# First attention: batches written out, operands made two batches ahead, row sums from the exponentials

## The edit

The loop over pairs of batches is gone, and every batch is written out. All eight x tiles have buffers of their own and are loaded at the start from one queue, the constants from ScalarE's queue, each with a semaphore. The operands q and k are made two batches ahead of their use in the normalizations, between the score tiles. The sum of a normalized row is the sum of its exponentials times its reciprocal, taken on VectorE; ScalarE's scaled copy of the probabilities is gone. In the first normalization gamma, the factor and beta are folded into two operations that take a scalar per row. In the third one the mean is taken as zero and the variance as var / (var + eps) of the second; GpSimd works out its factor (var * rstd * rstd + eps) ** -0.5, and ScalarE multiplies x1 by it.

```diff
+    CHAIN = 4
...
-        attsum = sb("attsum", [P, 2, NT])
-        probs = sb("probs", [P, 2, NT, L])
-        att = sb("att", [P, 2, L])
+        attsum = sb("attsum", [P, NT])
+        probs = sb("probs", [P, NT, L])
         h = sb("h", [P, NT, P])
         h2 = sb("h2", [P, NT, P])
-        x1 = sb("x1", [P, 2, NT, P])
-        z1 = sb("z1", [P, 2, NT, P])
+        x1 = sb("x1", [P, NB, NT, P])
+        z1 = sb("z1", [P, NB, NT, P])
...
+            for n in range(NB):
+                sp.dma_start(x[:, n, :, :], x_in[n].rearrange("(t p) d -> p t d", p=P)).then_inc(x_loaded[n], 16)
+            for n in range(NB):
+                sp.wait_ge(x1_ready, n + 1)
+                sp.dma_start(x1_out[n], x1[:, n, :, :]).then_inc(stored, 16)
+                sp.wait_ge(z1_ready, n + 1)
+                sp.dma_start(z1_out[n], z1[:, n, :, :]).then_inc(stored, 16)
+            sp.wait_ge(stored, 32 * NB)
...
+            def find_factor(n):
+                s = n % 2
+                chain = Chain(pool, factor_chain, n, 3)
+                if n >= 2:
+                    pool.wait_ge(z1_ready, n - 1)
+                pool.wait_ge(norm2.rstd_ready, n + 1)
+                chain.step(pool.tensor_tensor(factor[:, s, :], norm2.rstd[:, :], norm2.rstd[:, :], ALU.mult))
+                chain.step(pool.tensor_tensor(factor[:, s, :], factor[:, s, :], norm2.mv[:, :, 1], ALU.mult))
+                chain.step(pool.tensor_tensor(factor[:, s, :], factor[:, s, :], norm2.consts[:, 0, :], ALU.add))
+                pool.tensor_tensor(factor[:, s, :], factor[:, s, :], norm2.consts[:, 1, :], ALU.pow)\
+                    .then_inc(factor_ready, 1)
+                chain.done()
+            AHEAD = 3
             norm.constants(pool)
-            pool.wait_ge(consts, 96)
-            add_bfc(0, 0, 1)
-            add_beta(0, 0)
-            steps(step, pool)
+            norm2.constants(pool)
+            pool.wait_ge(bfc_loaded, 16)
+            pool.wait_ge(bet_loaded, 16)
+            for n in range(AHEAD):
+                add_bfc(n)
+                add_beta(n)
+            for n in range(NB):
+                norm.root(pool, n + 1)
+                norm2.root(pool, n + 1)
+                find_factor(n)
+                if n + AHEAD < NB:
+                    add_bfc(n + AHEAD)
+                    add_beta(n + AHEAD)
...
+            def transpose(n):
+                pe.wait_ge(x_loaded[n], 16)
+                if n >= 1:
+                    pe.wait_ge(vsum_sb, n)
                 for t in range(NT):
-                    last = pe.transpose(ps[0][:, t * P:(t + 1) * P], x[:, s, t, :], ident[:, :])
+                    last = pe.transpose(ps_xT[:, t * P:(t + 1) * P], x[:, n, t, :], ident[:, :])
                 last.then_inc(xT_ps, 1)
+            def queries(n):
                 pe.wait_ge(xT_sb, n + 1)
-                pe.matmul(ps[1][:, :], wqkv[:, 0, :], xT[:, :], start=True, stop=True).then_inc(qk_ps, 1)
-                pe.matmul(ps[2][:, :], wqkv[:, 1, :], xT[:, :], start=True, stop=True).then_inc(qk_ps, 1)
-            def step(it, s, ahead):
-                n = 2 * it + s
+                if n >= 1:
+                    pe.wait_ge(q_sb, n)
+                pe.matmul(ps_q[:, :], wqkv[:, 0, :], xT[:, :], start=True, stop=True).then_inc(q_ps, 1)
+            def keys(n):
+                if n >= 1:
+                    pe.wait_ge(k_sb, n)
+                pe.matmul(ps_k[:, :], wqkv[:, 1, :], xT[:, :], start=True, stop=True).then_inc(k_ps, 1)
+            def value_sum(n):
+                pe.matmul(ps_xT[:, 0:1], wqkv[:, 2, :], xsum[:, n % 2:n % 2 + 1], start=True, stop=True).then_inc(v_ps, 1)
+            def output_row(n):
+                pe.wait_ge(vsum_sb, n + 1)
+                if n >= 1:
+                    pe.wait_ge(chain_s, CHAIN * (n - 1) + 2)
+                pe.matmul(ps_fc[:, 0:P], vsum[:, :], wfc[:, :], start=True, stop=True).then_inc(fc_ps, 1)
+            def scores(n, i):
                 pe.wait_ge(q_sb, n + 1)
                 pe.wait_ge(k_sb, n + 1)
-                for i in range(NT):
-                    pe.wait_ge(p_sb, NT * n + i + 1)
-                    pe.matmul(ps[4 + i][:, :], qT[:, s, i * P:(i + 1) * P], kT[:, s, :], start=True, stop=True)\
-                        .then_inc(s_ps, 1)
-                if ahead:
-                    front(n + 1, 1 - s, it + 1 + s)
-                pe.wait_ge(fc_read, n + 1)
-                pe.matmul(ps[3][:, 0:1], wqkv[:, 2, :], xsum[:, s:s + 1], start=True, stop=True).then_inc(v_ps, 1)
-                pe.wait_ge(vsum_sb, n + 1)
-                pe.matmul(ps[3][:, P:2 * P], vsum[:, :], wfc[:, :], start=True, stop=True).then_inc(fc_ps, 1)
-            pe.wait_ge(consts, 96)
-            front(0, 0, 1)
-            steps(step, pe)
+                if n >= 1:
+                    pe.wait_ge(exp_done, NT * (n - 1) + i + 1)
+                pe.matmul(ps_s[i][:, :], qT[:, n % 2, i * P:(i + 1) * P], kT[:, n % 2, :], start=True, stop=True)\
+                    .then_inc(s_ps, 1)
+            pe.wait_ge(ident_loaded, 16)
+            transpose(0)
+            pe.wait_ge(wqkv_loaded, 16)
+            queries(0)
+            keys(0)
+            value_sum(0)
+            transpose(1)
+            for i in range(NT):
+                scores(0, i)
+            pe.wait_ge(wfc_loaded, 16)
+            output_row(0)
+            queries(1)
+            keys(1)
+            value_sum(1)
+            for n in range(NB):
+                if n + 2 < NB:
+                    transpose(n + 2)
+                if n + 1 < NB:
+                    scores(n + 1, 0)
+                    scores(n + 1, 1)
+                    output_row(n + 1)
+                if n + 2 < NB:
+                    queries(n + 2)
+                if n + 1 < NB:
+                    scores(n + 1, 2)
+                if n + 2 < NB:
+                    keys(n + 2)
+                    value_sum(n + 2)
+                if n + 1 < NB:
+                    scores(n + 1, 3)
...
+            def take_operands(n):
+                act.wait_ge(q_ps, n + 1)
+                if n >= 2:
+                    act.wait_ge(s_ps, NT * (n - 1))
+                act.activation(qT[:, n % 2, :], ps_q[:, :], ACT.Copy).then_inc(q_sb, 1)
+                act.wait_ge(k_ps, n + 1)
+                act.activation(kT[:, n % 2, :], ps_k[:, :], ACT.Copy).then_inc(k_sb, 1)
+                act.wait_ge(v_ps, n + 1)
+                if n >= 1:
+                    act.wait_ge(fc_ps, n)
+                act.activation(vsum[:, :], ps_xT[:, 0:1].broadcast_to([P, P]), ACT.Copy).then_inc(vsum_sb, 1)
+            def exponentials(n):
                 for i in range(NT):
                     act.wait_ge(negm_ready, NT * n + i + 1)
-                    act.activation(probs[:, s, i, :], ps[4 + i][:, :], ACT.Exp, bias=negm[:, i:i + 1],
-                                   scale=SCALE, accum_out=rowsum[:, i:i + 1]).then_inc(p_sb, 1)
-                if ahead:
-                    front(n + 1, 1 - s)
-                act.wait_ge(v_ps, n + 1)
-                act.activation(vsum[:, :], ps[3][:, 0:1].broadcast_to([P, P]), ACT.Copy).then_inc(vsum_sb, 1)
-                act.wait_ge(rinv_ready, n + 1)
-                for i in range(NT):
-                    act.wait_ge(att_done, NT * n + i + 1)
-                    act.activation(att[:, i % 2, :], probs[:, s, i, :], ACT.Copy, scale=rinv[:, i:i + 1],
-                                   accum_out=attsum[:, s, i:i + 1]).then_inc(att_done, 1)
-            act.sem_inc(p_sb, NT)
-            act.sem_inc(att_done, 2)
-            front(0, 0)
-            steps(step, act)
+                    act.activation(probs[:, i, :], ps_s[i][:, :], ACT.Exp, bias=negm[:, i:i + 1],
+                                   scale=SCALE, accum_out=rowsum[:, i:i + 1]).then_inc(exp_done, 1)
+            def scale_rows(n):
+                act.wait_ge(x1_ready, n + 1)
+                act.wait_ge(factor_ready, n + 1)
+                for t in range(NT):
+                    last = act.activation(z1[:, n, t, :], x1[:, n, t, :], ACT.Copy,
+                                          scale=factor[:, n % 2, t:t + 1])
+                last.then_inc(z1_ready, 1)
+            act.dma_start(ident[:, :], ident_in).then_inc(ident_loaded, 16)
+            act.dma_start(wqkv[:, :, :], w_qkvT.rearrange("d (c e) -> d c e", c=3)).then_inc(wqkv_loaded, 16)
+            act.dma_start(bfc[:, :], row_on_all(b_fc)).then_inc(bfc_loaded, 16)
+            act.dma_start(bet[:, :], row_on_all(beta)).then_inc(bet_loaded, 16)
+            act.dma_start(wfc[:, :], w_fcT).then_inc(wfc_loaded, 16)
+            act.dma_start(gam[:, :], row_on_all(gamma)).then_inc(gam_loaded, 16)
+            turned(0)
+            take_operands(0)
+            turned(1)
+            exponentials(0)
+            take_operands(1)
+            for n in range(NB):
+                if n + 2 < NB:
+                    turned(n + 2)
+                if n >= 1:
+                    scale_rows(n - 1)
```

(162 more changed lines are left out.)

## What the kernel has to compute

```python
qkv = jnp.einsum('bsd,ed->bse', x, w_qkv)
q, k, v = jnp.split(qkv, 3, axis=-1)
att = jax.nn.softmax(jnp.einsum('bqd,bkd->bqk', q, k) * scaling, axis=-1)
y = jnp.einsum('bqk,bvd->bqd', att, v)      # sum over k of att, times sum over rows of v
y = jnp.einsum('bqd,ed->bqe', y, w_fc) + b_fc
h = x + y
mu, var = jnp.mean(h, -1, keepdims=True), jnp.var(h, -1, keepdims=True)
a = (h - mu) * jax.lax.rsqrt(var + LN_EPS) * gamma + beta
x1 = layernorm(x + a)                        # leaves the stage
z1 = (x1 - mean(x1)) / sqrt(var(x1) + EPS)   # leaves the stage, goes to the next one
```

## Where the time went without the edit

| what | value |
|---|---|
| time, median of 3 runs | 2204.28 us (2189.57 to 2207.71) |
| the profiled execution, its own time | 2203.24 us |
| span of the profile | 2201.5 us |
| granted TensorE clock, whole span | 0.844 of full |
| last store of the first stage issued | 180.59 us into the span |
| first load of the second stage issued | 183.16 us |

### Profiler output for the unedited kernel

One profiled execution on the slowest core, in us unless ns is written; L12 is line 12 of the kernel. 1 busy time (PEld: TensorE's weight loads), 2 busy tenths in 40 slices (PEclk: granted clock), 3 DMA queues, 4 the chain that ended last, 5 costly groups with the idle time before them and its releaser, 6 DMA issues. The chain is left out here.

```text
span 2201.5 us, 53937 instructions
## 1 busy us (share of the span) xinstructions
PE 1600.2 (73%) x19079; PEld 991.7 (45%) x19079; DVE 1297.3 (59%) x3126; ACT 1055.4 (48%) x2028; POOL 343.9 (16%) x659
## 2 busy tenths in 40 slices
PE   5532447777754999996536998687879787899647
PEld 2211214444433666663223555454546454555423
DVE  4774277667635666764314766474657565667636
ACT  4332316656722333222325766465657565667333
POOL 2232325545441000001300000000000000000023
PEclk8766659989966999998757988797989898889869
DMA  1114722222144121212889999898999999899621
GB/s 38 43 40 140 236 58 63 60 55 62 38 131 155 65 84 53 105 54 81 267 226 332 373 344 345 296 342 284 348 338 341 351 323 352 274 346 350 193 83 57
DMA packets 190973, 425.29 MB, mean 193 GB/s; under 512 B 37328, under 2 KB 86384, under 8 KB 181328
## 3 DMA queue, kind: packets, MB, share of 16 engines
q1 hardware_dynamic: 167776, 242.57, 35.5%
q10 hardware_dynamic: 12240, 150.28, 16.8%
q0 software_dynamic: 10720, 29.11, 5.1%
HBM read 218.59 MB, written 203.03 MB: 192 GB/s over the span
## 5 line engine op out<-in xcount | busy, mean ns | idle before, releaser
L2078 DVE CUSTOM_DVE_ANT_0 r_shifted<-r_ps_ac,r_shifted 128x512 f32<-128x512 f32 x512 | 351.9, 687 | 343.5 <-PE r_ps_ac L1955 327.0
L2044 ACT ACTIVATE r_probs<-r_ps_keys 128x512 f32<-128x512 f32 x512 | 309.7, 605 | 275.0 <-PE r_ps_keys L1962 249.5
L2023 ACT ACTIVATE r_wide<-r_ps_wide 128x512 f32<-128x512 f32 (+1 forms) x576 | 329.8, 590 | 102.1 <-PE r_ps_wide L1946 101.2
L1962 PE MATMUL r_ps_keys<-r_ident,r_shifted 128*128 128x128 f32 x2048 | 334.1, 288 | 7.5 <-issue 5.5
L1962 PEld LDWEIGHTS r_ps_keys<-r_ident,r_shifted 128*128 128x128 f32 x2048 | 273.8, 149 | 56.4 <-issue 15.4
L1946 PE MATMUL r_ps_wide<-r_r,r_qv 48*32 48x96 bf16 (+12 forms) x6144 | 238.3, 257 | 77.3 <-issue 67.2
L2086 DVE TENSOR_SCALAR r_shifted<-r_shifted,r_mx 128x512 f32<-128x512 f32 x512 | 249.2, 487 | 18.3
L1955 PE MATMUL r_ps_ac<-r_k,r_qu 128*128 128x512 bf16 x512 | 211.7, 414 | 60.8 <-DMA r_v<-v 32.8
L860 ACT ACTIVATE c_probs<-c_ps_keys 128x512 f32<-128x512 f32 (+1 forms) x384 | 174.8, 530 | 154.6 <-PE c_ps_keys L786 154.5
L1946 PEld LDWEIGHTS r_ps_wide<-r_r,r_qv 48*32 48x32 bf16 x6144 | 103.6, 95 | 179.0 <-issue 177.1
L1422 ACT ACTIVATE e_silu<-e_ps_a 128x1024 f32<-128x1024 f32 x64 | 65.7, 1027 | 216.1 <-PE e_ps_a L1355 215.9
(11 more groups left out here) (214 smaller groups left out, 2157.0 us busy)
## 6 DMA issues: line engine op xcount, KB each, us to landing
skew<-r_wide ACTq DMA_DIRECT2D x64, 2224.0 KB, 11.8
r_shifted<-skew SPq DMA_DIRECT2D x64, 2048.0 KB, 18.0
e_weight_all<-weights SPq DMA_DIRECT2D x8, 2048.0 KB, 7.4
c_qk<-qk_stacks POOLq DMA_DIRECT2D x64, 192.0 KB, 3.7
stack<-d_part SPq DMA_DIRECT2D x96, 128.0 KB, 2.7
qk_stacks<-b_part SPq DMA_DIRECT2D x48, 128.0 KB, 3.6
qk_stacks<-b_part POOLq DMA_DIRECT2D x48, 128.0 KB, 3.7
stack<-d_part POOLq DMA_DIRECT2D x48, 128.0 KB, 3.7
```

Source lines behind the costliest of these rows:

```text
L1962: last = pe.transpose(ps_keys[u % 2][:, j * P:(j + 1) * P], shifted[:, s, u, j * P:(j + 1) * P], ident[:, :])
L2023: act.activation(wide[:, s, c, lo:hi], ps_wide[bk % BANKS][:, 0:hi - lo], ACT.Copy).then_inc(wide_sb, 1)
L2044: act.activation(probs[:, h % 2, :, b * P:(b + 1) * P], ps_keys[u % 2][:, :].rearrange("p (j i) -> p j i", j=NT), ACT.Exp, scale=SCALE).th ...
L2078: dve.tensor_tensor_reduce(out=shifted[:, s, u, :], in0=ps_ac[u % 2][:, :], in1=shifted[:, s, u, :], scale=1.0, scalar=LOWEST, op0=ALU.add ...
```

## A guess before measuring

VectorE was taken to bound the first stage: batches from 19.6 to 11.3 us by sum, taken as 12.7; 55 us over 8 batches plus 2 at the start, 2204 - 57 = 2147 us, 8 in 10 between 2125 and 2172.

## On the chip

Faster: a run takes 2.9% less time than it did.

The changed kernel takes 2134.95 us (median of 4 runs, 2128.78 to 2142.59) where the kernel before took 2196.93 beside it: a ratio of 0.9707, with a 95% interval of 0.9666 to 0.9749. The forecast was 2147 us, within 2125 to 2172.

What follows compares the result with a forecast made beforehand.

Steps and rivals of the forecast that it cites:

- VectorE's path: First stage: VectorE's work and waits set a batch of 19.6 us, VectorE busy 14.85 of 20 us.
- The other side that I feared: First stage: in-order queues take turns (10.9, 5.5, 3.2 us), a batch takes 19.6 us again, 2204 us; within 1%: 0.05.
- The sum of a batch: First stage, per batch: 19.6 - 4.7 - 1.1 - 1.5 - 1.4 + 0.4 = 11.3 us.
- the pieces: VectorE, per batch: third normalization 4.7 us, fused passes 1.1, second root's wait 1.5, scaled copies' wait 1.4; 0.4 added.
- The costs set against it: First stage: exponentials directly behind maxima and copies, GpSimd's additions, TensorE's bound; a batch taken as 12.7 us, not 11.3.
- The bound that I put on TensorE and its handovers: First stage: TensorE, 10.9 us at a granted clock of 0.66, with handovers bounds a batch near 12.5 us.
- The third reason: ScalarE, first stage: the next batch's exponentials now follow all maxima and the operands' copies directly; no size of its own.
- my 7: First stage: each batch 7 us less, 55 us over 8 batches.

## Afterwards

### Why the prediction was right

**The bound was named rightly.** I said that VectorE's path sets a batch and that the gain is what leaves it. That is the main cause: the third normalization, ScalarE's scaled copies and two separate passes came off VectorE's path. With this shorter work in the former order the first stage fell from 183.2 to 138.8 us (the program took 2137 us, but some 19 us of that gain lie in stages that the edit does not touch); with the new order and the former work it stayed at 184.0 us, and the program took 2192 us. Put back one at a time into the new kernel, the third normalization lengthened the first stage by 31.0 us and the copies by 22.9. All of the former work lengthened it by 65.0, which leaves 11.1 for the fused passes, by subtraction. The other side that I feared, engines that take turns so that a batch takes 19.6 us again, did not show: in a batch of 11.1 us VectorE was busy 10.2, TensorE 7.8 and ScalarE 5.8.

**The sum of a batch held.** From 19.6 us I took the pieces off down to 11.3; batches without GpSimd's additions took 11.1. The pieces put back into the new kernel measured otherwise than I had them: the third normalization 3.9 us a batch (I had 4.7, with an application of 2.04 us that an addition had slowed), the copies 2.8 (I had 1.4, as two maxima used to fill part of that wait), and 1.4 are left for the fused passes (I had 1.1).

**The costs set against it came to the right size in part by luck.** I forecast 12.7 us a batch, 1.4 above the sum, and the seven intervals averaged 12.5. Of the reasons given, only GpSimd's additions were real, and I had sized them by a pass of 1.96 us against 1.11; both additions met the same pass, which took 3.10, in five of seven intervals. Without the additions every batch took about 11.1 us. The bound that I put on TensorE and its handovers, about 12.5 us at a granted clock of 0.66, did not hold: with operands made only one batch ahead, a batch without additions took 11.1 us at a clock of 0.70, and batches with additions took 13.1 us at 0.70, TensorE busy for 10.71 of them, as at 0.95. The third reason, that exponentials follow the maxima directly, cost nothing, as the application of the second normalization lies beside them.

The additions slow VectorE piece by piece. Of the four pieces of the pass of 3.10 us, two took 0.34 us and two took 1.37 and 1.30; the two long ones ended about when GpSimd's two additions, of 1.26 us each, did. The Trainium skill, page "SBUF — State Buffer", section "SBUF: two separate sides", says that VectorE and GpSimd share a pair of ports as an exclusive lock, held for the whole instruction, so that the later one is fully blocked; on VectorE's side it counts operations in a mode that uses both ports, and operations with two inputs in SBUF. The trace agrees with the blocking, for this pass and for a fused pass with two inputs in SBUF, which beside one addition took 2.08 us instead of 1.19.

**The gain of the stage was counted too small by 7 us, most of it in one interval.** I took all 8 batches at 7 us less, 55 us, and 2 us for the start: 57. The stage gave 64.1. The first interval between two reciprocals, and the last reciprocal, before:

```profile
20.29 0.18 DVE L352 RECIPROCAL a_rinv<-a_rowsum 128x4 f32<-128x4 f32 x1 [0.85 <-ACT a_probs L319]
26.46 0.69 DVE L342 TENSOR_REDUCE a_mx<-a_ps 128x1 f32<-128x512 f32 x1 [6.00 <-PE a_ps L291]
...
44.94 0.16 DVE L352 RECIPROCAL a_rinv<-a_rowsum 128x4 f32<-128x4 f32 x1
...
162.78 0.17 DVE L352 RECIPROCAL a_rinv<-a_rowsum 128x4 f32<-128x4 f32 x1
```

and the first interval after:

```profile
17.06 0.18 DVE L408 RECIPROCAL a_rinv<-a_rowsum 128x4 f32<-128x4 f32 x1 [0.92 <-ACT a_probs L362]
...
30.12 0.16 DVE L408 RECIPROCAL a_rinv<-a_rowsum 128x4 f32<-128x4 f32 x1
```

The first interval fell from 24.7 to 13.1 us, 11.6 instead of my 7: VectorE had waited 6.0 us in it for the scores of the second batch. I had taken 19.6 us for every batch and missed this one. The other six gave 43.2 us, 7.2 each. The start gave 3.2 us instead of 2. The last batch, with its store, fell from 20.4 to 14.3 us: 6.1, a little less than my 7.

The time of 2135 us lies 12 below the forecast of 2147. Of these, 7 are the base: I subtracted from 2204 us, the median of three runs, and with a fourth run the kernel before had a median of 2197. The gain was 62 us instead of 57.

**The new order matters only once the work is short, and shows less in the whole time than in the stage.** In the trace it takes another 20 us from the first stage (138.8 to 119.0, and 139.1 to 119.2 in a second pair). They lie in the start, the first two and the last two intervals between batches, and do not come from making operands two batches ahead. In the medians of whole times the kernels differ by 2 and by 4 us. The stages that both share took between 1995.5 and 2012.9 us in these four traces; in the second pair they took about the same in both kernels, and the traced executions differ by 23 us. Why the medians show so much less stays open.

**Later stages did not keep their times**, though I had assumed that they would: over all traces the stages behind the first took 1995.5 to 2018.3 us.

### What to carry to other kernels

Where one in-order engine sets the period, walk through its instructions between two equal points, add up work and waits, and take off what leaves. Work that leaves this engine, dropped or moved to one with slack (here ScalarE and GpSimd), was worth its full length in every batch. Reordering alone is worth what it hides of that engine's waits, less what it bares elsewhere: with the former work it gave nothing here. Count the first and the last batch by themselves, as the first can hold a wait of its own. An experiment in one stage is read from that stage in the trace: the medians of whole times showed 2 to 4 of 20 us here.

### What the runs showed of the hardware

The relative attention stage, which no kernel here changes, took between 931.6 and 953.0 us in the traces. This is one stretch over that whole stage, for the kernel before:

```profile
1125.40:2078.40 953.00, 777.75 (x12816) 495.68 (x12816) 584.17 (x1539) 587.86 (x1121) 0.00 (x0) 0.87 0.93 323
```

the changed kernel:

```profile
1061.30:2008.00 946.70, 790.89 (x12816) 500.98 (x12816) 585.28 (x1539) 588.00 (x1121) 0.00 (x0) 0.87 0.94 325
```

and the new work in the former order (this trace lacks some of TensorE's matmuls, 12629 of 12816 are in it, so its busy time is not held against the others):

```profile
1075.00:2010.80 935.80, 741.12 (x12629) 493.65 (x12816) 585.06 (x1539) 589.27 (x1121) 0.00 (x0) 0.89 0.95 329
```

VectorE and ScalarE do the same work in all three, and the granted clock is 0.87, 0.87 and 0.89 where the stage takes 953.0, 946.7 and 935.8 us. The clock is not all of it, as the shortest, 931.6 us, had 0.88; that was the changed kernel with the third normalization back on VectorE. Of six runs of the changed kernel on one chip three took, over the whole program, 2116.8 us at a clock of 0.862, 2129.8 at 0.857 and 2152.3 at 0.845. Whether something in a kernel's first stage moves the clock 1,000 us later, or chance does, these runs don't tell.

GpSimd's power on 128x4 values took 1.01 to 1.08 us and its other operations on 128x4 values about 0.20: the factor's three small steps cost less than its one power.
